# Maxima scores beside the scores in crossed PE tiles, and values behind the output projection

## The edit

The maxima products write to the other half of the partitions (`other_rows`), so their PE tiles are crossed to those of the scores of the same rows. They are issued in turn with the scores: products of window 0 of both, products of window 1 of both, then masks and shifts in turn. Both score waits now stand ahead of the mixed group. The values of unit b (one slot later than before, when it was unit a) are computed between the output projection and the second half, and go to bank 6, which the weighted values also use; the weighted values therefore wait until ACT has read them. ACT copies the values out between the two exponentials.

```diff
@@ buffers
-        y_ps, v_ps = bank[5][:, 0:TOK], bank[5][:, TOK:2 * TOK]
+        y_ps, v_ps = bank[5][:, 0:TOK], bank[6][:, TOK:2 * TOK]
         num_ps = bank[6][:, 0:TOK]
...
+        other_rows = rows_of[::-1]
@@ ScalarE
-            def slot(d, c, a, **_):
+            def slot(d, c, b, a):
                 if live(*c):
                     exp(*c, 0)
                 if live(*d) and d[0] == 1:
                     layer2_input(d[1])
+                if live(*b):
+                    values(*b)
                 if live(*c):
                     exp(*c, 1)
                 if live(*a):
                     q_k(*a)
-                    values(*a)
@@ TensorE
-            def maxima_scores(l, n, v):
+            def maxima_wait(l, n, v):
...
-                for par in range(2):
-                    w = 2 * v + par
-                    at_w = slice(w * WTOK, (w + 1) * WTOK)
-                    for i in range(QUADS):
-                        last = mm(s_win[rows_of[i // 2], i % 2, par], q_b[l][quad[i], at_w],
-                                  kbd_v[l][quad[i], :, at_w], start=par == 0, stop=l == 1 and par == 1)
...
-            def scores(l, n, v):
+
+            def scores_wait(l, n, v):
...
+            def maxima_product(l, n, v, par):
+                at_w = slice((2 * v + par) * WTOK, (2 * v + par + 1) * WTOK)
+                for i in range(QUADS):
+                    last = mm(s_win[other_rows[i // 2], i % 2, par], q_b[l][quad[i], at_w],
+                              kbd_v[l][quad[i], :, at_w], start=par == 0, stop=l == 1 and par == 1)
+                if l == 1 and par == 1:
+                    last.then_inc(s_done[l], 1)
...
+            def both_scores(c, b, v):
+
+                if live(*c):
+                    scores_wait(*c, v)
+                if live(*b):
+                    maxima_wait(*b, v)
                 for par in range(2):
...
+                    if live(*c):
+                        score_product(*c, v, par)
+                    if live(*b):
+                        maxima_product(*b, v, par)
                 for par in range(2):
...
+                    if live(*b):
+                        maxima_mask(*b, v, par)
+                    if live(*c):
+                        score_shift(*c, v, par)
...
             def project_out(l, n):
...
-                wait_unit(pe, v_sb, (l, n + 1), per=2)
...
-            def weighted_values(l, n):
+            def weighted_values(l, n, b):
                 wait(pe, v_sb[l], n * 2 + 2)
+                if live(*b):
+                    wait(pe, v_sb[b[0]], 2 * b[1] + 2)
...
-            def values(l, n, d):
+            def values(l, n):
                 wait_unit(pe, v_sb, before(l, n), per=2)
-                if live(*d):
-                    wait_unit(pe, y_out if d[0] == 2 else {1: xn_ready[2]}, d, per=4)
...
                 for v in range(2):
-                    if live(*c):
-                        scores(*c, v)
-                    if live(*b):
-                        maxima_scores(*b, v)
+                    both_scores(c, b, v)
                     if live(*d) and v == 0:
                         project_out(*d)
+                    if live(*b) and v == 0:
+                        values(*b)
                 if live(*a):
                     queries_keys(*a)
                 if live(*c):
                     denominators(*c)
                 if live(*b):
                     maxima_rows(*b)
-                if live(*a):
-                    values(*a, d)
                 if live(*c):
-                    weighted_values(*c)
+                    weighted_values(*c, b)
```

More of the change, by code:

```diff
@@ L748, in scores @@
-                if v == 0:
-                    wait(pe, max_bd_done[l], n + 1)
+            def maxima_product(l, n, v, par):
[5 more added lines that the diff above has]
+                    last.then_inc(s_done[l], 1)
@@ new lines, in maxima_mask @@
+            def maxima_mask(l, n, v, par):
+                w = 2 * v + par
+                if l == 2 and w > 0:
+                    for i in range(QUADS):
+                        last = mm(s_win[other_rows[i // 2], i % 2, par], region[quad[i], w, :],
+                                  other[quad[i], w, None, :].broadcast_to([ROWS, QH, WTOK]), start=False,
+                                  stop=par == 1)
+                    if par == 1:
+                        last.then_inc(s_done[l], 1)
@@ new lines, in score_product, with score_shift @@
+            def score_product(l, n, v, par):
+                at_w = slice((2 * v + par) * WTOK, (2 * v + par + 1) * WTOK)
+                for i in range(QUADS):
+                    mm(st_win[rows_of[i // 2], i % 2, par], kT[l][quad[i], at_w], qbd_v[l][quad[i], :, at_w],
+                       start=par == 0, stop=False)
+            def score_shift(l, n, v, par):
+                if par == 0:
+                    if l == 2 and v == 1:
+                        for i in range(QUADS):
+                            mm(st_win[rows_of[i // 2], i % 2, 1], region[quad[i], 3, :],
+                               other[quad[i], 3, None, :].broadcast_to([ROWS, QH, WTOK]), start=False, stop=False)
+                    if v == 0:
+                        wait(pe, max_bd_done[l], n + 1)
+                for i in range(QUADS):
+                    last = mm(st_win[rows_of[i // 2], i % 2, par], shift_rows[quad[i], 2 * v + par, :],
+                              max_bd[quad[i]], start=False, stop=par == 1)
+                if par == 1:
+                    last.then_inc(st_done[l], 1)
@@ L750, in scores @@
+            def both_scores(c, b, v):
[3 more added lines that the diff above has]
+                    maxima_wait(*b, v)
+                for par in range(2):
+                    if live(*c):
+                        score_product(*c, v, par)
+                    if live(*b):
+                        maxima_product(*b, v, par)
                 for par in range(2):
-                    for i in range(QUADS):
-                        last = mm(st_win[rows_of[i // 2], i % 2, par], shift_rows[quad[i], 2 * v + par, :],
-                                  max_bd[quad[i]], start=False, stop=par == 1)
@@ L754, in scores @@
-                last.then_inc(st_done[l], 1)
+                    if live(*b):
+                        maxima_mask(*b, v, par)
+                    if live(*c):
+                        score_shift(*c, v, par)
             def project_out(l, n):
@@ L813, in maxima_rows @@
                 for i in range(QUADS):
-                    rows = rows_of[i // 2]
+                    rows = other_rows[i // 2]
                     last = mm(maxT_ps[quad[i], :], neg_max[rows, i % 2, :], MB["ident_b"][rows, :], start=True,
```

## The computation

```python
def _mhsa(x, w_qkv, b_qkv, w_o, b_o, mask):
    B, S, _ = x.shape
    hd = D // NH
    qkv = x @ w_qkv + b_qkv
    q, k, v = jnp.split(qkv, 3, axis=-1)
    ...
    scores = jnp.einsum('bqhd,bkhd->bhqk', q, k) / jnp.sqrt(jnp.float32(hd))
    if mask is not None:
        scores = scores + mask[:, None, :, :]
    attn = jax.nn.softmax(scores, axis=-1)
    out = jnp.einsum('bhqk,bkhd->bqhd', attn, v).reshape(B, S, D)
    return out @ w_o + b_o
...
y = _mhsa(_window_partition(x), w_qkv, b_qkv, w_o, b_o, None)
y = _window_reverse(y)
ys = jnp.roll(y, shift=(-SH, -SW), axis=(1, 2))
...
ys = _mhsa(_window_partition(ys), w_qkv, b_qkv, w_o, b_o, mask)
...
x = x + _L0_conv_ref(_gn(x), ...)
x = x + _L1_conv_ref(_gn(x), ...)
```

## Where the time went without the edit

| | value |
|---|---|
| median of 3 runs | 437.26 us (434.81 to 438.2) |
| profiled execution: its own time | 441.23 us |
| profiled execution: span | 439.4 us |
| mean granted PE clock | 0.932 |
| PE busy (matmul) | 374.0 us, 85% |
| DVE (VectorE) busy | 275.9 us, 63% |
| ACT (ScalarE) busy | 195.1 us, 44% |
| POOL (GpSimd) busy | 158.0 us, 36% |
| chain that ended last, by engine | PE 69%, DVE 10%, ACT 10%, issue 5% |
| 220 to 260 us: PE, DVE, ACT busy; PE clock | 37.36, 27.98, 21.61 us of 40; 1.00 |

### Profiler output for the unedited kernel

How to read it: one execution, slowest core, us unless ns; L and a number is a source line. 1 busy time by engine, 2 the same in 40 slices (tenths; PEclk the granted TensorE clock), 3 DMA queues, 4 the chain that set the end, 5 groups by cost and what they waited for, 6 DMA issues and landing times.

```text
span 439.4 us, 15699 instructions
## 1 busy us (share of the span) xinstructions
PE 374.0 (85%) x6492; PEld 253.8 (58%) x6492; DVE 275.9 (63%) x420; ACT 195.1 (44%) x375; POOL 158.0 (36%) x95
## 2 busy tenths in 40 slices
PE   5986789999999999999999999998767998809991
PEld 4763346766666666666666666665443477304680
DVE  1452166766666766776767767765528699992352
ACT  1134245455455455555555455454225877002130
POOL 1004054453453463363363364351300355103461
PEclk9996599999999999999999999999957999956996
DMA  8200000000000000000000000000000000000123
GB/s 242 88 0 2 0 1 4 3 3 0 0 0 0 0 0 0 0 0 0 0 0 0 0 0 0 0 0 3 1 1 1 1 0 1 0 0 1 38 65 90
DMA packets 9173, 6.02 MB, mean 14 GB/s; under 512 B 576, under 2 KB 8896, under 8 KB 9152
## 3 DMA queue, kind: packets, MB, share of 16 engines
q1 hardware_dynamic: 9152, 5.71, 4.5%
HBM read 3.61 MB, written 2.10 MB: 13 GB/s over the span
## 4 chain that ended last, share of the span: by engine, by line
PE 69%; DVE 10%; ACT 10%; issue 5%; DMA 2%; SPq 2%; POOL 1%; ACTq 0%; DVEq 0%; POOLq 0%
PE st_both L742 16%; ACT arena L376 8%; PE bank L791 8%; PE bank L781 7%; PE bank L808 5%; PE bank L798 5%; PE st_both L693 4%; PE st_both L752 3%; PE bank L799 3%; PE s_both L698 2%; DVE lam_r L643 2%; DVE arena L641 2%; PE s_both L721 2%; PE st_both L909 2%; DVE neg_max L549 2%
## 5 line engine op out<-in xcount | busy, mean ns | idle before, releaser
L310 POOL TENSOR_TENSOR arena<-kT,mat 128x1024 bf16<-128x1024 f32 x32 | 60.6, 1892 | 158.3 <-ACT kT L395 158.3
L549 DVE TENSOR_REDUCE neg_max<-s_both 128x16 bf16<-128x1024 f32 x64 | 78.3, 1224 | 45.6 <-PE s_both L721 33.0
L376 ACT ACTIVATE arena<-st_both 128x1024 f32<-128x1024 f32 x64 | 65.5, 1023 | 74.8 <-PE st_both L752 74.8
L742 PE MATMUL st_both<-arena,kT 32*64 32x256 f32 x1024 | 72.6, 398 | 16.8 <-ACT arena L376 10.5
L556 DVE RECIPROCAL rden<-bank 128x256 f32<-128x256 f32 x32 | 55.9, 1748 | 20.9 <-PE bank L791 20.9
L313 POOL TENSOR_TENSOR arena<-qT,mat 128x1024 f32<-128x1024 f32 x32 | 60.6, 1894 | 0.0
L742 PEld LDWEIGHTS st_both<-arena,kT 32*64 32x64 f32 x1024 | 36.9, 134 | 35.0 <-issue 23.1
L408 ACT ACTIVATE arena<-bank 64x256 f32<-64x256 f32 x64 | 24.2, 378 | 48.5 <-PE bank L781 47.8
L791 PE MATMUL bank<-arena,mat 128*32 128x256 f32 x512 | 35.9, 400 | 1.9 <-ACT arena L376 1.8
L781 PE MATMUL bank<-arena 128*32 128x64 f32 x2048 | 36.0, 223 | 0.0
L326 POOL COPY inp_b<-inp_r 128x512 f32<-128x512 f32 x8 | 17.5, 2183 | 45.6 <-DVE inp_r L619 45.6
(11 more groups left out here) (137 smaller groups left out, 595.1 us busy)
## 6 DMA issues: line engine op xcount, KB each, us to landing
gate<-x SPq DMA_DIRECT2D x8, 256.0 KB, 5.1
out<-o_sb SPq DMA_DIRECT2D x32, 64.0 KB
mat<-mats SPq DMA_DIRECT2D x1, 676.0 KB, 5.6
inp_b<-bmats SPq DMA_DIRECT2D x1, 672.0 KB, 6.3
mat<-mats SPq DMA_DIRECT2D x1, 128.0 KB, 2.2
vec<-vecs SPq DMA_DIRECT2D x1, 5.0 KB, 5.3
```

Source lines behind the costliest of these rows:

```text
L310: nc.gpsimd.tensor_tensor(kbd_v[l], by_head(kT[l]), head_only, ALU.mult).then_inc(k_bd[l], 1)
L376: act.activation(P_row[:, v], st_both[:], ACT.Exp).then_inc(exp_done[l], 1)
L549: nc.vector.tensor_reduce(neg_max[:, :, v * 2 * QH:(v + 1) * 2 * QH], s_both[:].rearrange("p s (c k) -> p s c k", k=WTOK), AX.X, ALU.max, ...
L742: mm(st_win[rows_of[i // 2], i % 2, par], kT[l][quad[i], at_w], qbd_v[l][quad[i], :, at_w], start=par == 0, stop=False)
```

## Timing with the edit

New time over old: 1.0166, so slower.

The kernel after takes 444.57 us (median of 4 runs, 443.58 to 447.65), the kernel before in the same comparison 437.57 us. The ratio is 1.0166, with a 95% interval of 1.0113 to 1.0219: 1.7% slower, 7.0 us.

A forecast was written before the change was run, and what follows sets the result against it. The prediction took a chain across engines (max_bd, reciprocal, oT, then projection and first reduction) as the bound; a pair of slots gains 0.1 to 0.2 us, times 16: 2 to 3 us, giving 434.5 us, range 426 to 444.

The forecast's parts named there:

- the second half's scores now wait for the first maxima reduction as well: Second scores of each slot: a new wait for the first reduction; no start moved in even slots, 207.5 for 207.23 in odd.
- The stated way to slower: Crossed tiles: float32 and bf16 products do not overlap, a pair loses 0.35 us, about 443 us; slower by over 1%: 0.25.
- Removed matmul work: Each slot: 16 small maxima products and the mask products may run beside the scores; perfect overlap 0.5 us a pair, 429 us.
- a chain over VectorE: Steady loop: max_bd, reciprocal and oT on VectorE come before the projection and first reduction, and set the matmul engine's order.
- Even slot: First kind of slot: second scores start unmoved, then a shorter way to the query projection; gain about 0.2 us.
- The start of the second scores: Even slot: the reduction ends near 199.1, hand-over near 199.27, second scores began at 199.19, so their start does not move.
- The rest of the slot: Even slot, from second scores to the query projection: 1.4 us expected with mixing instead of 1.67.
- Odd slot: Second kind of slot: second scores at 207.5 instead of 207.23, shorter mixed scores give time back; sum 0 to +0.1 us.
- Shorter mixed scores: Odd slot, after the second scores start: mixing gives back 0.2 to 0.3 us.
- Values behind the projection: Values (0.68 us) leave the stretch before oT, where they were free cover; about 0.6 us between projection and second scores.

## Afterwards

### Why the prediction was wrong

The prediction was 434.5 us, 0.6% less than before; measured were 444.57, 1.7% slower and just outside the range of 426 to 444.

The names used here: kbd is the product in which GpSimd spreads the keys over the heads for the approximate maxima; oT is the normalised output that VectorE writes after its reciprocal, and the projection reads it; first and second scores are the f32 score products of the two halves of a slot, and the first reduction is the maxima reduction of the first half. The length of a slot is the distance between the starts of two reciprocals; an even slot is the first of the loop body.

**The main cause: the waits in front of the first score product.** The change puts the four waits of the maxima products (for the maxima and max_bd of the unit before, for kbd and for the bf16 queries) ahead of the score products, beside their three. With the maxima's four waits moved ahead and nothing else done to the kernel before, no product moved, it took 455.83 us instead of 437.92, and the idle time ahead of the first scores grew from 0.49 to 1.01 us in even slots and from none to 0.64 in odd ones. With three of the seven waits taken out of the kernel after, ones that other waits imply, it took 437.60 us: 7.0 us less, without touching the mixing. (Two of the three stood there before the change too, and the kernel before was not run without them; so this prices a wait, and the run with the waits moved shows the cause.) With the maxima products and their waits put back behind the scores in the first half, everything else of the change kept, it took 432.04 us. Two prices lie in it:

- Working through the waits. In even slots, the first of a loop body, seven waits leave TensorE idle for 1.05 us where three left 0.49. Halving GpSimd's kbd product, so that it ended 0.57 us before TensorE's last product, left this at exactly 1.05 us, so kbd's lateness is not in it. The Trainium skill ("Perfetto Trace Analysis", section "Identifying Dependency Chains") says that further wait conditions may become instructions of their own ahead of the one that waits; the gaps here, 0.49 us with three waits and 1.01 to 1.05 with seven, agree with that.
- Being early. In odd slots kbd is late: with its product halved the gap fell from 0.91 to 0.34 us, the slot from 8.29 to 8.06, and the kernel took 439.6 us. The 0.34 left, where before there was no gap, is the first price again: kbd had ended 0.30 us before TensorE's last product did.

**The step that failed.** The prediction took from the moved waits only that "the second half's scores now wait for the first maxima reduction as well". It did not price the same move in the first half, where the wait for kbd comes some 1.1 us earlier, before any score product covers it; this term stood at nothing and measured 0.56 us of idle time in an even and 0.91 in an odd slot. The rows needed were there: before, kbd ended at 204.89 at the head of an odd slot whose scores began at 204.71, and the values that were to leave stood ahead of both. The stated way to slower, float32 and bf16 products that do not overlap, gave nearly the right time (443) by a mechanism that did not occur.

**Removed matmul work: right, and right that it would hardly pay.** The scores with sixteen bf16 products mixed in take 0.88 us to the first shift product, as without any. TensorE's busy time fell by 3.6 us in 40. The prediction said that a chain over VectorE would keep most of this gain, and in odd slots it does: with the maxima products put back behind the scores in the first half, the projection of odd slots waits 0.86 us for oT; with the reciprocal halved on top of kbd the odd slot drops by a further 0.34 us and the kernel from 439.6 to 434.6.

**Even slot, forecast a gain of 0.2 us: measured 0.10 (8.90 to 8.80).** The forecast had two terms. The start of the second scores was not to move; counted from the reciprocal before it, it came 0.16 us later (4.39 us before, 4.55 after), because TensorE, held up at its head, is itself late: the exponential ends at 217.38 and its own values at 217.46, and the scores start at 217.73. The rest of the slot was to be about 0.27 us shorter, and was 0.26 (4.51 to 4.25). With three waits fewer the second scores start 0.14 us behind the first reduction and 0.20 us earlier than before, and the slot takes 8.45 us, a gain of 0.45: the head took the difference.

**Odd slot, forecast 0 to +0.1 us: measured +0.53 (7.76 to 8.29).** Both terms were mis-sized. The second scores were to start 0.27 us later (206.15, 0.67 and 0.6 in fact add up to 207.42, 0.19 later) and start 0.57 us later (3.53 to 4.10 us from the reciprocal). Of this 0.23 us go with kbd's lateness; the other 0.34 stay with kbd halved, and also with the maxima put back behind the scores in the first half. There the hand-over from oT to the projection is 0.36 us (217.87 to 218.23) where 0.15 was taken: TensorE really stands waiting, and a further wait stands behind that one. Shorter mixed scores were to give back 0.2 to 0.3 us and gave back 0.04 (4.23 to 4.19). The query projection does come sooner, 1.35 us behind the second scores instead of 1.57, but the denominators need the second exponential, and that starts 1.47 us behind the second scores (208.99 to 210.46) where it was 1.46 before (207.23 to 208.69): the mixing does not make the f32 scores themselves any shorter. The denominators start within 0.15 us of its end in both kernels (211.48 to 211.58; 209.71 to 209.86).

**Values behind the projection: the forecast counted them as a cost, 0.6 us.** They are needed there. With the mixed scores alone, values in their old place, the kernel took 456.09 us (median of four, 449.47 at the lowest): the second scores then wait 0.88 us for the exponential or 0.78 for the reduction, which the maxima products had covered before they were mixed in. The steps along the change are, per pair of slots: waits ahead +1.23, mixing -0.18, values moved -0.62, together the +0.43 measured.

**What stays open.** The kernel with the maxima late in its first half took 432.04 us against 437.85, by the ratio of runs 1.1% less, but its loop accounts for only 13 x 0.15 = 2.0 us. In the profiled executions (spans 429.4 and 439.4 us) 3.2 us of the difference lie ahead of the first reciprocal of the 32 units, 4.7 between the first and the last (the loop's 2.0 among them), and 2.1 behind the last. The granted clock was higher outside the loop: 0.92 against 0.87 in the first 67 us, 0.82 against 0.69 from 311 to 330 us. Whether that is the cause was not tested.

### What to carry to other kernels

Work of a bottleneck engine that is removed may have been the cover of someone else's latency. Before merging two groups of instructions, list the waits that move forward with them: each costs its own issue time where nothing covers it, and its producer must have ended before the new place. Take out waits that other waits imply where they stand at the head of a loop body; three of them were worth 7 us here.

A releaser that the profile names for a multiple wait is a suspect, not a finding. Make the suspect finish earlier and see whether the gap moves.

### What the runs showed of the hardware

- Seven register-valued waits at the head of a loop body left TensorE idle for 1.01 and 1.05 us, three for 0.49 us: 0.13 to 0.14 us for each one more. In the run with kbd halved it was 1.05 us although kbd had ended at 210.97 and TensorE's last product at 211.54. In the second slot of the loop body three left no gap and seven 0.34 us.
- Float32 and bf16 products of 32 rows and 64 columns in crossed tiles, four tiles of each, ran at the same time over the same rows: 0.88 us for the float32 ones with and without sixteen bf16 ones among them.
- TensorE restarted 0.36 us after the end of what it waited for where one more wait stood behind that one (205.91 to 206.27, 217.87 to 218.23), and 0.15 us after it in the kernel before, where the exponential's wait is the last (end at 207.08, scores at 207.23).
